# The last product of a transformer layer in two Strassen levels, with its accumulators in SBUF and its inner sums in PSUM

### Which function is being tuned?

```python
x  = hidden_states                       # (8, 2048, 2048), one sequence per core
xn = layernorm(x)
attn = softmax(16 heads share q.k / rank 64) @ (xn @ Wv.T) @ Wo.T
hidden = silu(xn @ W1.T) * (xn @ W3.T)   # 2048 x 8192
ffn  = fwht(hidden) @ W2.T               # 8192 -> 2048
out  = x + attn + ffn
```

### Which lines change?

The last product is done in two levels. The outer level is still seven products of block sums (`ORDER`), but each is cut into quarters again: a step `w` (28 of them: outer product, half of the depth `kh`, half of the rows `s`) computes seven inner products, each two PSUM tiles of ten matmuls of 128 x 512 (`KS`). It is the variant of Winograd with four sums of left quarters (s1 to s4) and four of right quarters (t1 to t4), which VectorE now makes in SBUF during the stage, and with partial results kept in PSUM: ScalarE copies a PSUM pair to another (`copy_u1`, `copy_u2`), and later products add to the copy. VectorE adds the four finished quarters into the tiles `rq`, `vq` and `oq` in SBUF, the second inner product into two of them (`early`). The outer sums that are stored are those of the same variant: four block sums in SBUF in place of those before. The sums for step 0 are made inside the last FFN unit, and their loads are issued from the last but one unit on. The x tiles are loaded in four turns and added in steps 4, 5, 13, 14, 16, 17, 24 and 25. The number of matmuls of the last product goes from 14 x 5 x 64 = 4480 to 28 x 7 x 20 = 3920.

```diff
...
+ORDER = (1, 2, 6, 7, 4, 5, 3)
...
+NW = 28
+KS = 10
...
-    da = [at(f"da{i}", kb, 8 * 512, BF16) for i, kb in enumerate((212, 168, 0, 24, 48, 72))]
-    db = [at(f"db{i}", kb, 8 * 1024, BF16) for i, kb in enumerate((152, 184, 8, 32, 56, 80))]
-    acc = [at(f"acc{i}", kb, 1024, F32)
-           for i, kb in enumerate([96 + 4 * j for j in range(14)] + [176, 180])]
...
+    at_ = [[at("at00", 178, KS * 512, BF16), at("at01", 0, KS * 512, BF16)],
+           [at("at10", 76, KS * 512, BF16), at("at11", 86, KS * 512, BF16)]]
+    bt = [at(f"bt{i}", kb, KS * 512, BF16) for i, kb in enumerate((168, 198, 188, 34, 10, 44, 54))]
+    st = [at(f"st{i}", kb, KS * 256, BF16) for i, kb in enumerate((20, 25))]
+    rq = [at(f"rq{i}", 96 + 4 * i, 1024, F32) for i in range(8)]
+    vq = [at(f"vq{i}", 128 + 4 * i, 1024, F32) for i in range(8)]
+    oq = [at(f"oq{i}", kb, 1024, F32) for i, kb in enumerate((160, 208, 212, 216, 30, 64, 68, 72))]
...
+    slots = [dict(zip(("11", "12", "22", "21", "t1", "t2", "t4"), range(7)))]
+    for n in range(1, NW // 2):
+        b = slots[-1]
+        slots.append({"11": b["11"], "12": b["t1"], "22": b["t2"], "t1": b["21"], "t2": b["22"], "21": b["12"],
+                      "t4": b["t4"]})
+    def bslot(n, q):
+        return bt[slots[n][q]]
+    def aquarter(w, q):
+        k = 256 * (q in ("21", "22"))
+        return at_[w % 2][q in ("12", "22")][:].rearrange("p (k x) -> p k x", x=512)[:, :, k:k + 256]
...
+    def which(w):
+        return (w // 2) % 2, ORDER[w // 4], w % 2
+    def prod(w, pos):
+        return 7 * w + pos + 1
+    region = {"a": buf(2), "b": buf(0), "d": buf(3), "e": buf(1)}
...
+    EXTRA = {4: 1, 5: 2, 13: 3, 14: 4, 16: 5, 17: 6, 24: 7, 25: 8}
...
+            def load_a(w, e):
+                kh, m, s = which(w)
+                t = at_[w % 2][e]
+                if w >= 2:
+                    eng.wait_ge(prod_full, prod(w - 2, 6 if e else 4))
+                for j in range(2):
+                    c = (4 * kh + 2 * e + j) * 128
+                    eng.dma_start(out=cols(t, j, 512), in_=s_as[ATTBLK[m], s * 512:(s + 1) * 512, c:c + 128],
+                                  transpose=True).then_inc(a_in[w % 2][e], 16)
+                p0 = 16 * kh + 8 * e
+                eng.dma_start(out=t[:, 2 * 512:KS * 512].rearrange("p (k x) -> p k x", x=512),
+                              in_=s_hs[HBLK[m], s, :, p0:p0 + 8, :]).then_inc(a_in[w % 2][e], 16)
+            def load_b(n, q):
+                kh, m, _ = which(2 * n)
+                e, c = q in ("21", "22"), q in ("12", "22")
+                k = 20 * kh + KS * e
+                if n >= 1:
+                    eng.wait_ge(prod_full, prod(2 * n - 1, {"11": 0, "12": 1, "22": 2, "21": 4}[q]))
+                eng.dma_start(out=bslot(n, q)[:].rearrange("p (k x) -> p k x", x=512),
+                              in_=s_ws[BBLK[m], :, c * 1:c * 1 + 1, k:k + KS, :].rearrange("p c k x -> p (c k) x")
+                              ).then_inc(b_in[n % 2][q], 16)
...
+            for u in range(NU):
+                if u == NU - 2:
...
+                    load_b(0, "11")
+                    load_a(0, 0)
+                    load_b(0, "12")
+                    load_b(0, "22")
...
                 if u == NU - 1:
-                    load_group(1)
+                    eng.wait_ge(up_full, up(NU - 1, 1))
+                    load_a(0, 1)
+            eng.wait_ge(up_full, 7 * NU)
+            load_b(0, "21")
+            load_a(1, 0)
+            load_a(1, 1)
             store_hid(2 * NP - 1)
-            for n in range(2, NGRP):
-                load_group(n)
...
+            for w in range(NW):
+                n, s = divmod(w, 2)
+                if w >= 1 and w + 1 < NW:
+                    load_a(w + 1, 1)
+                if s == 1 and n < NW // 2 - 1:
+                    for q in ("11", "12", "22", "21"):
+                        load_b(n + 1, q)
+                if w + 2 < NW:
+                    load_a(w + 2, 0)
...
+                if u == NU - 1:
+                    eng.wait_ge(up_full, up(u, 1))
+                    b_sum(0, "t1")
...
+                if u == NU - 1:
+                    a_sum(0, "s1")
...
+                if u == NU - 1:
+                    b_sum(0, "t2")
+                    a_sum(0, "s2")
...
+            def b_sum(n, q):
+                b = {k: bslot(n, k)[:] for k in ("11", "12", "22", "21", "t1", "t2", "t4")}
+                if n >= 1 and q != "t3":
+                    eng.wait_ge(prod_full, prod(2 * n - 1, {"t1": 3, "t2": 5, "t4": 6}[q]))
+                if q == "t1":
+                    eng.wait_ge(b_in[n % 2]["11"], 16 * (n // 2 + 1))
+                    eng.wait_ge(b_in[n % 2]["12"], 16 * (n // 2 + 1))
+                    eng.tensor_tensor(out=b["t1"], in0=b["12"], in1=b["11"], op=ALU.subtract).then_inc(t1_done, 1)
...
+                if q == "t2":
+                    eng.wait_ge(b_in[n % 2]["22"], 16 * (n // 2 + 1))
+                    eng.wait_ge(t1_done, n + 1)
+                    eng.tensor_tensor(out=b["t2"], in0=b["22"], in1=b["t1"], op=ALU.subtract).then_inc(t2_done, 1)
...
+            def a_in_all(w):
+                kh, _, _ = which(w)
+                eng.wait_ge(a_in[w % 2][0], 16 * 3 * (w // 2 + 1))
+                eng.wait_ge(a_in[w % 2][1], 16 * 3 * (w // 2 + 1))
+            def a_sum(w, q):
+                if w >= 1 and q in ("s1", "s2"):
+                    eng.wait_ge(prod_full, prod(w - 1, {"s1": 2, "s2": 5}[q]))
+                    if q == "s1":
+                        eng.wait_ge(s4_done, w)
+                if q == "s4":
+                    eng.wait_ge(prod_full, prod(w, 1))
+                dst = blocks(ssum(w, q), 256) if q != "s3" else None
+                if q == "s1":
+                    a_in_all(w)
+                    eng.tensor_tensor(out=dst, in0=aquarter(w, "21"), in1=aquarter(w, "22"), op=ALU.add).then_inc(s1_done, 1)
...
+                if q == "s2":
+                    eng.wait_ge(s1_done, w + 1)
+                    eng.tensor_tensor(out=dst, in0=blocks(ssum(w, "s1"), 256), in1=aquarter(w, "11"),
+                                      op=ALU.subtract).then_inc(s2_done, 1)
+                if q == "s4":
+                    eng.wait_ge(s2_done, w + 1)
+                    eng.tensor_tensor(out=dst, in0=aquarter(w, "12"), in1=blocks(ssum(w, "s2"), 256),
+                                      op=ALU.subtract).then_inc(s4_done, 1)
...
-            for n in range(14):
-                m = DPOS[n % 7]
-                if n == 13:
...
-                    break
-                for tt in range(4):
-                    eng.wait_ge(pair_full, 4 * n + tt + 1)
...
-                    for qd, sign in DADD[m]:
-                        dst = acc[qd * 4 + tt]
-                        eng.tensor_tensor(out=dst[:], in0=dst[:], in1=buf(PAIR[tt]),
-                                          op=ALU.add if sign > 0 else ALU.subtract).then_inc(acc_add, 1)
+            a_sum(0, "s3")
...
+            def add_tiles(w, tiles, adds, s, landed, n):
+                for q in QUARTERS:
+                    i = quad_tile(s, q)
+                    eng.wait_ge(done[q], w - 1)
+                    eng.wait_ge(landed, n)
+                    eng.tensor_tensor(out=tiles[i][:], in0=tiles[i][:], in1=adds[i][:], op=ALU.add).then_inc(pre_done, 1)
+            def extra_adds(w):
+                kh, m, s = which(w)
+                if w in (4, 5):
+                    add_tiles(w, vq, rq, s, v_in[s], 64)
...
+            def early(w):
+                kh, m, s = which(w)
+                if w < 2:
+                    return
+                for q in ("22", "12"):
+                    ready(w, q)
+                    eng.wait_ge(prod_full, prod(w, 1))
+                    if m == 5:
+                        i = quad_tile(s, q)
+                        eng.tensor_tensor(out=vq[i][:], in0=vq[i][:], in1=region["d"], op=ALU.add)
+                        eng.tensor_tensor(out=rq[i][:], in0=rq[i][:], in1=region["d"], op=ALU.add).then_inc(d_read, 1)
+                    else:
+                        eng.tensor_tensor(out=target(w, q), in0=source(w, q), in1=region["d"],
+                                          op=ALU.subtract if m == 4 else ALU.add).then_inc(d_read, 1)
+            def both(w, q, src, op):
+                kh, m, s = which(w)
+                i = quad_tile(s, q)
+                if m == 5:
+                    eng.tensor_tensor(out=vq[i][:], in0=vq[i][:], in1=src, op=ALU.add)
+                    eng.tensor_tensor(out=rq[i][:], in0=rq[i][:], in1=src, op=ALU.add).then_inc(done[q], 1)
+                else:
+                    base = target(w, q) if q in ("22", "12") else source(w, q)
+                    eng.tensor_tensor(out=target(w, q), in0=base, in1=src, op=op).then_inc(done[q], 1)
+            def final(w, q):
+                kh, m, s = which(w)
+                op = ALU.subtract if m == 4 else ALU.add
+                if q == "11":
```

(218 more changed lines are left out.)

257 lines of the change are left out of this document (128 added, 129 removed).

### Where does the old version spend its time?

How to read it: one execution, slowest core, us unless ns; L and a number is a source line. 1 busy time by engine, 2 the same in 40 slices (tenths; PEclk the granted TensorE clock), 3 DMA queues, 4 the chain that set the end, 5 groups by cost and what they waited for, 6 DMA issues and landing times.

```text
span 3091.1 us, 40725 instructions; the slowest of 8 cores (3084.8 to 3091.1 us)
## 1 busy us (share of the span) xinstructions
PE 3057.9 (99%) x14976; PEld 1356.2 (44%) x14976; DVE 1401.0 (45%) x2181; ACT 775.3 (25%) x979; POOL 110.7 (4%) x213
## 2 busy tenths in 40 slices
PE   7999999999999999999999999999999999999999
PEld 3454344444444444444444444444444444444444
DVE  1446775555555555677676777772112100111111
ACT  1453442333333333243433444330000000000000
POOL 1100000000000000000000000000000000000000
PEclk9999999999999999999999999999999999999999
DMA  9992659887878787578786878767999999886761
GB/s 183 203 214 76 201 197 183 177 165 170 163 172 162 172 161 170 125 187 206 191 196 190 210 190 214 182 175 230 287 295 296 288 310 280 270 263 224 252 230 69
DMA packets 316575, 628.18 MB, mean 203 GB/s; under 512 B 73440, under 2 KB 242400, under 8 KB 289120
## 3 DMA queue, kind: packets, MB, share of 16 engines
q1 hardware_dynamic: 183312, 344.02, 36.1%
q0 software_dynamic: 30096, 143.14, 29.1%
q10 hardware_dynamic: 102976, 138.42, 13.2%
HBM read 532.73 MB, written 204.47 MB: 238 GB/s over the span
## 4 chain that ended last, share of the span: by engine, by line
PE 97%; DMA 2%; DVE 1%; issue 0%; ACT 0%; POOL 0%; DVEq 0%; ACTq 0%; POOLq 0%
PE ps L1283 50%; PE ps L1319 31%; PE ps L1100 7%; PE ps L1174 5%; PE ps L1232 2%; DMA wvab<-wva 1%; DMA s_as<-asb 1%; PE ps L1120 0%; PE ps L1311 0%; PE ps L1206 0%; PE ps L1136 0%; DVE negm L727 0%; DVE wset L712 0%; POOL wob L440 0%; DVE abuf L669 0%
## 5 line engine op out<-in xcount | busy, mean ns | idle before, releaser
L1283 PE MATMUL ps<-xq,wset 128*128 128x512 bf16 x5120 | 1156.4, 379 | 0.9 <-DVE wset L712 0.5
L1319 PE MATMUL ps<-db,da 128*128 128x512 bf16 x4416 | 953.4, 379 | 2.2 <-DVE acc L865 2.2
L1283 PEld LDWEIGHTS ps<-xq,wset 128*128 128x128 bf16 x5120 | 493.8, 98 | 620.3 <-issue 36.9
L1319 PEld LDWEIGHTS ps<-db,da 128*128 128x128 bf16 x4416 | 432.0, 98 | 523.4 <-issue 2.6
L1283 PE MATMUL ps<-xq,raw 128*128 128x512 bf16 x2048 | 484.2, 379 | 0.0
L865 DVE TENSOR_TENSOR acc<-acc,ps 128x1024 f32<-128x1024 f32 x92 | 108.5, 1218 | 789.6 <-PE ps L1319 724.3
L1283 PEld LDWEIGHTS ps<-xq,raw 128*128 128x128 bf16 x2048 | 196.9, 98 | 249.2 <-issue 17.7
L1174 PE MATMUL ps<-bs,xq 128*128 128x512 bf16 x896 | 199.0, 381 | 7.2 <-DMA bs<-s_wb 4.6
L1100 PE MATMUL ps<-wob,wvb 128*128 128x512 bf16 x896 | 196.4, 379 | 0.2 <-DVE bs L541 0.2
L1032 ACT ACTIVATE wst<-ps 128x1024 bf16<-128x1024 f32 x128 | 131.8, 1030 | 121.3 <-PE ps L1232 106.4
L1016 ACT ACTIVATE t1ev<-ps 128x1024 bf16<-128x1024 f32 x128 | 124.0, 1023 | 142.8 <-PE ps L1232 142.8
(11 more groups left out here) (103 smaller groups left out, 1690.9 us busy)
## 6 DMA issues: line engine op xcount, KB each, us to landing
db<-s_ws SPq DMA_DIRECT2D x70, 2048.0 KB, 13.4
raw<-w POOLq DMA_DIRECT2D x64, 1024.0 KB, 11.2
s_hs<-hid SPq DMA_DIRECT2D x64, 896.0 KB, 7.4
s_ws<-wsb ACTq DMA_DIRECT2D x64, 896.0 KB, 6.0
da<-s_hs SPq DMA_DIRECT2D x56, 1024.0 KB, 16.1
w2b<-w POOLq DMA_DIRECT2D x64, 512.0 KB, 15.1
s_t<-t1ev ACTq DMA_DIRECT2D x64, 512.0 KB, 8.6
t1b<-s_t SPq DMA_DIRECT2D x128, 256.0 KB, 6.3
```

Source lines behind the costliest of these rows:

```text
L1283: mm = eng.matmul(bank(ubank(u, pos)), lhs[:, c * 1024 + d * 128:c * 1024 + (d + 1) * 128], xq[:, XBLK[i] * 8192 + d * 1024 + q * 512:XBLK ...
L1319: mm = eng.matmul(ps[:, PAIR[tt] * 1024 + c * 512:PAIR[tt] * 1024 + (c + 1) * 512], da[slot][:, kk * 512 + tt * 128:kk * 512 + (tt + 1) * ...
```

### How fast was the old version?

| | before |
|---|---|
| median of three runs, us | 3107.91 (3102.86 to 3680.27) |
| span of the profiled execution, slowest core, us | 3091.1 (cores 3084.8 to 3091.1) |
| granted TensorE clock, mean of each core | 0.999 to 1.000 |
| TensorE busy, us (share) | 3057.9 (99%) |
| VectorE busy, us (share) | 1401.0 (45%) |
| ScalarE busy, us (share) | 775.3 (25%) |
| share of the chain that ended last, by engine | PE 97%, DMA 2%, DVE 1% |

### What did the forecast say?

TensorE was taken to bound the last product. 3108 - 121 (matmuls removed) + 8 (smaller products) + 4 (FFN seam) = 2999, plus 4 for tight steps: 3003 us, range 2982 to 3050.

### Did it help?

The kernel now needs 4.0% less time.

The kernel after takes 2981.59 us (median of four runs, 2978.47 to 2986.09) against 3104.83 us before (3102.86 to 3107.91; with a fourth run, of 3680.27 us, the median is 3106.37). The ratio is 0.9601, 95% interval 0.9587 to 0.9616.

The account below looks back on a forecast made before the run.

Parts of the forecast that it names:

- 560 x 0.216 = 121 us: Last product, TensorE: the 560 matmuls that go all lie on the path that sets the end, saving 121 us.
- 16 us of losses: Given back from the gain: 8 us for smaller products, 4 us at the FFN seam, 4 us for tight steps.
- 8 us because products of 20 matmuls run slower than groups of 64: Last product: about 0.05 us more for each of 196 products, about 8 us in all.
- 4 us of idle at the seam with the FFN: Last FFN unit: VectorE has some 9 us more sums (t1, s1, t2, s2), needing a landed load; 4 us idle.
- 4 us for tight steps: Steps of outer product 5, with twelve adds: VectorE's 29.8 us comes just under TensorE's 30.2; 4 us allowed.
- The sums hidden in the steady state: Last product's steps: VectorE's 22.5 us (even) or 16.5 us (odd) should hide behind 30.2 us of matmuls.
- The rival of the forecast: Sums at 1.22 us per 1024 columns: even step 38 us, TensorE waits 7 us per pair; about 3100; no separate chance.
- the transfers: Last product's loads: 1.3 MB against 14 to 16 us for 1 to 2 MB, each issued over 10 us ahead.

### Why was the prediction right in its cause, and too cautious in its size?

**Main cause.** The change leaves 3920 of the last product's 4480 matmuls, and TensorE is bound there before and after. The forecast took 560 x 0.216 = 121 us from this. Measured: 123 us between the medians (3104.8 and 2981.6), of which 121 in the last product; on a core without a wait its matmuls take 966.95 us before and 846.22 us after. With the first inner product of every step computed twice, so that 4480 matmuls run again, those of the new kernel take 966.95 us too, and the kernel 3099.6 us against 3103.6, a difference that its interval doesn't tell from nothing. So the removed matmuls are the gain, and nothing else of the change adds or takes more than a few microseconds net.

**The step that failed: what is given back.** The forecast had 16 us of losses and came to 3003 us; 2981.6 lies just under its range (2982 to 3050). Another 3 us come from its start: it counted from 3107.9 us, and the kernel before takes 3104.8.
- *8 us because products of 20 matmuls run slower than groups of 64* (0.05 us for each of 196 products, which would be 10). Measured zero: 1392 matmuls in 300 us in both. The price came from dividing the busy time of an earlier stage's line by its count (199.0 us / 896 = 0.222), which also takes in the ends before waits and eight matmuls that took 3.47 us behind a wait of 2.3 us. In the chain of waits of the kernel before, the same line does 176 matmuls in 38.11 us, 0.2165 each, and FFN units of seven products of eight do 56 in 12.19 us, 0.2177.
- *4 us of idle at the seam with the FFN.* Measured zero, as TensorE goes through without a gap. Here the placement matters: with the four first sums made behind the FFN's, TensorE waited 3.2 us, and the last product took 5 us longer.
- *4 us for tight steps.* Of the right size, by luck: one wait of 3.2 us and 1.7 us of slower matmuls behind it on the slowest core, one of 2.6 us on another, none on the other six. The cause was a right quarter that landed after 18.5 us instead of 10.2, in a step where VectorE had no time left to catch up.

**The sums hidden in the steady state: right, but by the wrong test.** The forecast compared VectorE's 22.5 and 16.5 us per step with TensorE's 30.2. That holds (sums of 1.49 and 2.82 us, adds of 1.22), but a total does not show it. What counts is each sum's place in VectorE's order: t2, one of the sums of right quarters, ends about 3 us before its product is due in an ordinary step. With six of the eight sums made twice, VectorE still had less work than TensorE over an ordinary pair of steps (about 56 against 60 us) and idled around the waits, and the kernel took 3108.8 us, the whole gain lost: 13 waits for t2, 81 us on one core, and 28 us more because 20 matmuls behind a long wait took 5.9 to 7.3 us instead of 4.48. With 85% as much extra work placed behind t2 it took 3026.2 us.

**The rival of the forecast** was that strided sums run at the rate of the f32 adds, 1.22 us per 1024 columns, and bring the time to about 3100. They did not: the strided left sums took 1.49 us for 2560 columns and the unstrided right ones 2.82 us for 5120, 0.6 us per 1024 in both. The Trainium skill (VectorE: DVE Perf Modes, "The perf-mode tier table (the rule you actually need)") has a two-operand sum of bf16 in SBUF at twice the rate of one with a PSUM operand; this trace agrees, with 0.6 against 1.22 us per 1024 columns. The forecast priced such a slowdown at 7 us of waiting in each of 14 pairs of steps, about 98 us. With six sums doubled the kernel lost 127 us, with 13 waits of 6.2 us on average for t2. That the numbers are near each other is partly luck, since the forecast took its 7 us from an even step's total (38 us against 30), which with the doubled sums is only about 33.

**What the forecast left out: the transfers.** It took them as early enough and counted no gain from them. The last product moves 176.7 MB instead of 251.6. At the new pace, the old amount in the old order makes TensorE wait. With the old kernel cut to 3920 matmuls but with all its loads, it took 3016 us, 34 us more than the new one, and TensorE waited 16 to 30 us for left tiles. With an eighth of the loads cut as well (225.9 MB) it took about 2999 us. So some 30 us of the 123 are had from the lower count only if the loads keep up; the new arrangement sees to both, since its right quarters serve two steps. Of the last 17 us between that kernel and the new one, 14 lie in the last product, where each core waited in the main once for a left tile (2 to 8 us) and once for VectorE to read out PSUM (3 to 8 us). Whether it was the bytes or the place of the transposed loads in the queue that held up the left tiles wasn't settled.

### What carries over to other kernels?

Where TensorE is busy throughout at its full rate, as here, read the gain of a fast algorithm as its count of matmuls times the rate in an undisturbed stretch of the chain of waits, not a line's busy time over its count. Whether the sums hide is read from deadlines in the helping engine's order, one by one, and not from its total: here the engine was a third idle, yet a sum had only 3 us to spare, and 8.6 us of repeated sums up to the end of that one cost 5.6 us of waiting. A higher pace of TensorE also needs its loads at that pace; look at the share of the DMA engines before. Here it was 0.94, and one in eight of the matmuls left out alone ended in 16 to 30 us of waits.

### What did the runs show of the hardware?

- A wait of 5.6 us in an otherwise full stream of matmuls cost about 1.9 us more behind it: 20 matmuls of 512 columns took 6.36 us instead of 4.48, with a granted clock of 0.69 in that stretch and 1.00 in the next. In the same kernel the 14 waits of 4.4 to 9.0 us cost 1.4 to 2.8 us each in this way, and none of the waits of 0.3 to 1.9 us did.
- The time of a transfer to land grew with the load: 2 MB landed in 13.8 us (median) in the kernel before, and in 26.8 us when the same loads served seven eighths of the matmuls, so that the DMA engines were 0.9 busy or more until the loads ended.
- ScalarE copied 128 x 1024 f32 from one PSUM pair to another in 1.01 us while TensorE wrote to other banks, and matmuls then added to the copy at their usual pace (20 in 4.48 us).
